# Causal attention: the transposed tiles of a key group start behind the second score row of the next group, with one tile of two held back a row

**Trace summary.** How to read it: one execution, slowest core, us unless ns; L and a number is a source line. 1 busy time by engine, 2 the same in 40 slices (tenths; PEclk the granted TensorE clock), 3 DMA queues, 4 the chain that set the end, 5 groups by cost and what they waited for, 6 DMA issues and landing times. The chain is left out here.

```text
span 2061.6 us, 22718 instructions
## 1 busy us (share of the span) xinstructions
PE 1576.3 (76%) x7528; PEld 1148.0 (56%) x7528; DVE 1582.4 (77%) x2716; ACT 1171.6 (57%) x2066; POOL 453.0 (22%) x334
## 2 busy tenths in 40 slices
PE   4579878874879978884687988888387897887077
PEld 2368656633557856651556865664255785665055
DVE  5389776887578977779667988778867897767966
ACT  3147474575636737456474755556655673745647
POOL 5220101500440000331063000060134201024106
PEclk9799888897889979877798997898798997988579
DMA  7340200021032110003005120002202402001000
GB/s 282 111 119 11 93 1 26 21 92 42 6 84 65 35 67 1 26 21 123 11 6 122 31 97 0 26 3 71 73 9 53 99 11 92 1 1 62 0 11 6
DMA packets 33848, 103.57 MB, mean 50 GB/s; under 512 B 9114, under 2 KB 17628, under 8 KB 30253
## 3 DMA queue, kind: packets, MB, share of 16 engines
q1 hardware_dynamic: 32672, 99.07, 15.7%
q10 hardware_dynamic: 1053, 3.01, 0.4%
HBM read 67.27 MB, written 9.31 MB: 37 GB/s over the span
## 5 line engine op out<-in xcount | busy, mean ns | idle before, releaser
L868 DVE TENSOR_TENSOR probsT<-ring,probsT 128x512 fp32r<-128x512 f32 (+3 forms) x512 | 323.2, 637 | 97.0 <-ACT probsT L862 95.9
L862 ACT ACTIVATE probsT<-ring 128x512 fp32r<-128x512 f32 (+3 forms) x512 | 284.5, 558 | 181.5 <-PE ring L835 180.0
L835 PE MATMUL ring<-columns_sb,probs 128*128 128x128 f32 x1856 | 314.0, 287 | 64.7 <-ACT probs L1554 32.3
L835 PEld LDWEIGHTS ring<-columns_sb,probs 128*128 128x128 f32 x1856 | 232.4, 146 | 149.0 <-DVE probsT L868 51.9
L991 POOL TENSOR_TENSOR probsT<-probs,probsT 128x512 fp32r<-128x512 f32 x192 | 250.1, 1303 | 203.8 <-ACT probsT L1385 197.0
L1398 ACT ACTIVATE probs<-scores,nmax 128x1024 f32<-128x1024 f32 (+7 forms) x256 | 236.7, 925 | 59.0 <-DVE nmax L1635 58.8
L1635 DVE TENSOR_REDUCE nmax<-scores 128x1 f32<-128x1024 f32 (+7 forms) x256 | 252.3, 987 | 12.0 <-PE scores L1210 6.3
L513 POOL TENSOR_TENSOR st<-st,exponents 128x8 f32<-128x8 f32 (+2 forms) x36 | 53.9, 1501 | 759.2 <-DVE st L1916 359.6
L850 PE MATMUL context<-probsT,v_pad 128*128 128x512 f32 x448 | 199.8, 446 | 0.0
L1385 ACT ACTIVATE probsT<-probs 128x512 fp32r<-128x512 f32 x224 | 141.5, 632 | 76.4 <-PE context L1255 47.2
L853 PE MATMUL context<-probsT,v_pad 128*128 128x512 f32 x448 | 171.5, 383 | 5.9 <-DVE probsT L868 5.9
(11 more groups left out here) (411 smaller groups left out, 3594.0 us busy)
## 6 DMA issues: line engine op xcount, KB each, us to landing
region<-kept_m_hi SPq DMA_DIRECT2D x4, 2304.0 KB, 11.7
region<-kept_e_hi SPq DMA_DIRECT2D x4, 2048.0 KB, 9.3
region<-kept_m_lo SPq DMA_DIRECT2D x4, 1536.0 KB, 6.6
a_gate<-in_gateT SPq DMA_DIRECT2D x12, 512.0 KB, 3.5
halves<-in_gateT SPq DMA_DIRECT2D x12, 512.0 KB, 4.5
q_late<-q SPq DMA_DIRECT2D x16, 256.0 KB, 4.1
region<-kept_e_lo SPq DMA_DIRECT2D x4, 1024.0 KB, 4.8
region<-region SPq DMA_DIRECT2D x12, 256.0 KB, 4.5
```

The costliest lines, as they stand in the source:

```text
L835: ins = nc.tensor.transpose(R[k % 2][:, chunk(a)], probs[:, x % 2, a, chunk(j)], ident[:])
L862: nc.scalar.activation(probsT[:, 0, m % SPLIT, w:HALF], R[k % 2][:, w:HALF], ACT.Copy)\
L868: nc.vector.tensor_tensor(probsT[:, 1, m % SPLIT, w:HALF], R[k % 2][:, w:HALF], f(probsT[:, 0, m % SPLIT, w:HALF]), ALU.subtract).then_inc ...
```

**Old kernel.**

| | before |
|---|---|
| time, median of 3 | 2067.34 us |
| profiled execution, its own time | 2063.43 us |
| its span | 2061.6 us |
| mean granted TensorE clock | 0.859 of full speed |
| TensorE matmul busy | 1576.3 us (76%) |
| VectorE busy | 1582.4 us (77%) |
| ScalarE busy | 1171.6 us (57%) |
| GpSimd busy | 453.0 us (22%) |

**Reference program.**

```python
q = (h @ wq.T).reshape(Bx, Tx, NH, HD).transpose(0, 2, 1, 3)      # NH = 4 heads of HD = 16
k = (h @ wk.T).reshape(Bx, Tx, NKV, HD).transpose(0, 2, 1, 3)     # NKV = 2
v = (h @ wv.T).reshape(Bx, Tx, NKV, HD).transpose(0, 2, 1, 3)
q = q * cos + _rotate_half(q) * sin
k = k * cos + _rotate_half(k) * sin
scores = jnp.einsum('bhtd,bhsd->bhts', q, k) / jnp.sqrt(jnp.float32(HD))
scores = jnp.where(causal[None, None], scores, jnp.float32(-1e+30))
att = jax.nn.softmax(scores, axis=-1)
y = jnp.einsum('bhts,bhsd->bhtd', att, v).transpose(0, 2, 1, 3).reshape(Bx, Tx, Cx)
```

**Change tried.** For the causal attention alone (`lag`), and while there are still score rows to come, the tiles due at the first row of a group are all kept back until behind the second row's scores; at the later rows the last tile is kept back if two are due, or if it is the fourth row. Kept tiles come first behind the next row. Nothing is computed differently; only the order of the steps differs, on TensorE, VectorE and ScalarE alike.

```diff
-def attend_steps(groups, last_chunk, fix=False, prep=False, flush=False):
+def attend_steps(groups, last_chunk, fix=False, prep=False, flush=False, lag=False):
...
             due = todo[len(todo) * a // 4:len(todo) * (a + 1) // 4]
             if fix and len(due) > 1:
                 late.append(due.pop())
+            if lag and g < groups:
+                kept_back = len(due) if a == 0 else int(len(due) > 1 or a == 3)
+                late += due[len(due) - kept_back:]
+                due = due[:len(due) - kept_back]
             for t in due:
                 transpose(t)
     for t in late:
         transpose(t)
...
-                self.steps = attend_steps(groups, lambda g: 4 * (g % 2) + 3 if causal else NC - 1, name == "B", prep, name != "D")
+                self.steps = attend_steps(groups, lambda g: 4 * (g % 2) + 3 if causal else NC - 1, name == "B", prep, name != "D", causal)
```

**Estimate beforehand.** It took the order in which three engines hand over rows and tiles as the bound, no engine being full. Four sequences of 3 x 0.3 + 4 x 0.1 gave about 5 us more: 2072 us, between 2056 and 2084.

**Effect.** Change in run time: +0.81%.

The kernel after takes 2083.45 us against 2066.85 us before (medians of seven runs each): 1.0081 times as long, 95% interval 1.0063 to 1.0100, or 16.6 us more. The work is the same: the page counts the same 22718 instructions, VectorE and ScalarE are busy as long as before to within 1.4 us, only TensorE's products took 17 us more.

What follows compares the result with a forecast made beforehand.

Steps and rivals of the forecast that it cites:

- The chain behind the widest exponential: Start of an even group: first full low part about 2.0 us after that exponential, 1.0 later; loss near 0.3 us each.
- The odd groups: Odd group's start: early exponential gains perhaps 0.5 us, third row's scores pushed by more; net +0.1 us, four times a sequence.
- The way out that the prediction named: Causal attention: early scores let maxima and exponentials run ahead, saving 15 us to 2052 us; chance of any faster result 0.29.
- VectorE's 1.89 us hole: VectorE's largest gap, where an even group begins; closing by 1.3 us at twelve places would save 15 us.

**Why the prediction had the direction and missed the size.**

The kernel became 16.6 us (0.81%) slower for two main reasons, of which the prediction had one. At eight places of the program TensorE's clock falls from 2.4 to 1.2 GHz, which costs about 6.7 us where it happens; and the new order of the steps, at an unchanged clock, costs about 6.4 us in the causal attention. With TensorE kept busy by repeated turns of one tile in the wait behind an even group's first row, and nothing else altered, the clock stays up, the four causal attentions take 231.9 us instead of 238.5 (225.5 in the kernel before), and the kernel is 0.47% slower than before instead of 0.81%. The remaining 3.5 us lie outside the score rows of that stage, and whether the change has a part in them is not shown.

- **Direction and range: held, the range by luck.** The forecast was 2072 us, 5 us slower, in a range of 2056 to 2084 us; measured were 2083.45, at the very edge, and the clock, which makes about 40% of the loss, was in none of its terms. The likeliest value took less than a third of the loss.
- **The chain behind the widest exponential: right.** The prediction said that the change lengthens it: a score row, a product pair and a whole tile would stand between that exponential and the next high part, so that the first full low part comes about 2.0 us after it and not 1.0. Behind row 8, where the clock holds, it comes 2.03 us after it (277.78 - 275.75). The prediction put the net loss there at 0.3 us; with the clock held, the four rows of an even group take 8.86 us against 8.71, 0.15 more.
- **The odd groups: mis-sized.** It saw that two tiles and two product pairs ahead of the third row's scores push that row back by more than the early exponential frees, and put the net at 0.1 us; the four rows took 6.71 us instead of 6.27, 0.44 more. The term that it left out is VectorE's: the low parts of both tiles (1.15 us) now run ahead of the third row's maximum, which begins 0.92 us behind that row's mask product (287.56 - 286.64), against 0.62 us before (287.04 - 286.42), and this delay reaches the fifth row, which waits 0.65 us for the exponential. Yet the share between odd and even groups depends on where one tile is counted: with no tile crossing into the next group the odd rows take 6.21 us and the even rows 9.42. The figure to hold against the prediction is that of two groups: 0.6 us at the unchanged clock, where it had 0.4. Over the four sequences that is 6.4 us where it had 5.
- **The clock: missing.** This is the step that failed. The prediction priced waits only as delays of what waits, at the durations of the rows before, all taken at full clock. In the changed kernel TensorE waits 0.65 us, works about 0.5 us on a narrow row and one block of a held tile, and waits 1.05 us for the 1024-key exponential; behind rows 16 and 24 of each sequence it then runs at 0.50 of its clock for some 3.5 us, a tile takes 1.05 us instead of 0.60, and the four rows take 9.73 us instead of 8.86. That is 0.87 us at each of eight places. The Trainium skill, page "TensorE: Matmul & The Clock Gate", section "A second HAM failure mode: psum-queue depth-cycling", tells of a kernel in which short idle stretches between groups of products sufficed for the clock to swing between its two levels. This trace agrees: no single wait there was longer than 1.05 us.
- **What lets it fall: both halves of the change together.** The change keeps back all tiles due at a group's first row, and at later rows one tile of two or that of the fourth row. With only the first-row tiles kept back (1.0012) or only one tile of two at every row (0.9984, slightly faster than before) the clock stayed up. Only together do they leave the narrow row and the narrow held tile as the only work between two waits. Where a product pair took the place of that tile, the waits shrank to 0.54 and 0.77 us and the clock stayed up (1.0032). And a lone wait of 1.08 us, in the old order, did not lower it (the kernel took 1.0098 times as long for other reasons), so a rule like "a wait of one microsecond costs the clock" is refuted here. Which of the two waits would suffice with how little work between them was not tried. Behind row 8 almost the same two waits (0.58 and 1.05 us) passed without a fall; why the clock holds there and falls behind rows 16 and 24 stays open.
- **The way out that the prediction named did not come.** Early scores that let maxima and exponentials run ahead, closing VectorE's 1.89 us hole, would have given 2052 us, a figure below its own range. The hole did not close: behind row 16 VectorE waits 0.99 us for the held tile's low part and 1.75 us for the next tile's, and behind row 8, at full clock, 0.99 and 1.05 us.
- **Beyond the stage.** Of the 19.8 us between the two profiled executions, 13.1 lie in the causal attentions. Of the rest, a lower clock goes with 2.8 us: the same 109 products of the sparse attention took 33.1 us instead of 30.3, at 0.76 and 0.90 of the clock instead of 0.89 and 1.00, though neither their order nor their number had changed. Whether the change has a part in this is not shown: other stretches became shorter, and no run isolates it.

What stays open is the order half in detail. Keeping back the first-row tiles alone costs 0.3 us for two groups, keeping back one tile of two alone gains 0.2, both together cost 0.6 even with the clock up. In the old order, the first tile of a group losing its early blocks took 0.4 us for each group of rows by itself, so this may be part of it. How the two halves come to cost more together than their sum was not settled.

**What to carry to other kernels.**

Before tiles are moved behind a later row, ask what TensorE will do in each wait that ends on another engine: two waits with little between them can cost the clock, as the waits of 0.65 and 1.05 us did here, and then the loss is not the wait but what runs behind it at half speed, here for some 3.5 us. Read the granted clock in windows of a microsecond or two around the moved work, not as a mean over the stage, and, if it falls, fill the wait with harmless repeated work as a test: if the kernel gets faster and the granted clock stays up in that window, the clock was part of the cause. A change with two parts is worth trying in parts: here one part alone was slightly faster than before, and the two together 0.8% slower.

**What the runs showed of the hardware that was not expected.**

- A fall of TensorE's clock in the middle of a stage that had run at 1.00, behind two waits of 0.65 and 1.05 us with about 0.5 us of work between them; a lone wait of 1.08 us, with 2.24 us of work in the 2.38 us before it, left it at 1.00.
- The fall repeats behind rows 16 and 24 in all four sequences and, with the same steps, does not occur behind row 8 in any.
- Ten more turns of a 128-key block, put into the 1.05 us wait, cost no time and kept the clock: TensorE worked 1.37 us there, the next row's scores followed without a wait, and the four rows took 8.86 us, as they do where the clock holds without them (8.87).
